# Odd tiles of the layer norms on ScalarE, and a ternary stage whose rounding is split between ScalarE and VectorE

## The chip, the cores and the metric

The kernel runs on one core of one Trainium2 chip. TensorE multiplies matrices and turns tiles (a transpose is a matmul with the identity), VectorE, ScalarE and GpSimd work on rows, SyncE issues DMAs. Each engine takes its instructions in the order in which the program lists them; semaphores order the engines among each other. The metric is the device time of the whole kernel in microseconds, the median of three runs.

## The reference, cut to what matters

Eight sublayers run over 2048 tokens of 256 columns: four times an attention and a feed-forward part, each added to `x` behind a layer norm.

```
x = x + L0_xattn(layernorm(x), ctx)
x = x + L0_ffn(layernorm(x))          # routed, top 2 of 8 experts
x = x + L1_xattn(layernorm(x), ctx)
x = x + L1_ffn(layernorm(x))          # routed, adds its normed rows too
x = x + L2_xattn(layernorm(x), ctx)
x = x + L2_ffn(layernorm(x))          # expert choice
x = x + L3_xattn(layernorm(x), ctx)
x = x + L3_ffn(layernorm(x))          # ternary weights, 8-bit rows
```

The last one is

```
def weight_quant(w):
    scale = 1.0 / clip(mean(abs(w)), 1e-5)
    return clip(round(w * scale), -1, 1) / scale
def act_quant(x):
    scale = 127.0 / clip(max(abs(x), axis=-1), 1e-5)
    return clip(round(x * scale), -128, 127) / scale
def bitlinear(x, w): return act_quant(x) @ weight_quant(w).T
gate = silu(bitlinear(x, w_gate)); up = bitlinear(x, w_up)
return bitlinear(gate * up, w_down)   # 256 -> 1024 -> 256
```

## The kernel before

The 2048 tokens are 16 tiles of 128 rows. Each sublayer is a stage with its own block of instructions for every engine; a block ends when all engines have ended theirs. `layer_norm` is called at the start of each stage. VectorE computes the moments of all tiles (L208, L212), then the factors on small tiles of 16 columns, with ScalarE's square root between (L259), then normalizes tile by tile (L238); GpSimd takes tiles 6 and 12 (L275). In seven of the stages (in `L1_xattn` for the first four tiles alone) TensorE turns the normed rows (L290), two halves a tile, and ScalarE and VectorE copy the turned batches out of PSUM (L255, L195). In the norm of `L1_ffn` (`add_norm`) VectorE normalizes each tile twice, as `token_rows` (L238) and as `ln_once` (L242), and `ln_once` is added to `x`, tiles 0 to 10 by GpSimd (L279), 11 to 15 by VectorE (L246); GpSimd normalizes none there.

`ternary_ffn` has a preparation and a loop. In the preparation ScalarE sums the absolute values of the three weights (L2718); VectorE rounds and clamps each weight in three passes of 2048 columns (L2774 to L2776), then scales, rounds and clamps the rows `xh` into `xq` (L2784 to L2787). TensorE turns the weights in six lots of eight blocks (L2649), two lots for each weight, into four PSUM banks; ScalarE and VectorE copy the even and the odd lots (L2722, L2790).

The loop goes over the 16 tiles. For tile t TensorE turns `xq` (`turn_x`, L2661), multiplies by the gate and up weights (`gate_up`, L2671), turns the rounded hidden row (`turn_h`, L2680) and multiplies by the down weights (`down`, L2688). ScalarE copies the turned rows (`keep_x`, L2728), applies `silu` (L2735) and copies the turned hidden rows (`keep_h`, L2742). VectorE's `quantize` makes the product `hid` (L2796), its maximum (L2799), the level (L2800 to L2803) and `hq` in three passes (L2804, L2805, L2808); its `add` adds the result to `x` (L2812). The order is written out by hand. In round t of its loop

```
TensorE: gate_up(t), turn_x(t+1), turn_h(t-1), down(t-1)
ScalarE: silu(t), keep_x(t+1), keep_h(t-1)
VectorE: quantize(t), add(t-1)
```

The rounding is done by adding and subtracting the constant MAGIC.

Of the kernel before, what the change touches and what calls it, by code (L numbers as in the profile page):

```python
# [25 lines left out]
P = 128  # L26
# [113 lines left out]
def layer_norm(nc, k, eps, eps_again=None, rows=None, rows_too=False, add_norm=False, results=None, early=None, batches=BATCH):  # L140
# [9 lines left out]
    with ExitStack() as ctx:  # L150
# [7 lines left out]
        once_done = sem("ln_once_done")  # L158
# [10 lines left out]
        BY_POOL = [] if add_norm or batches < BATCH else [6, 12]  # L169
        BY_DVE = [t for t in range(tiles_n) if t not in BY_POOL]  # L170
        ADD_BY_POOL = 11

# [9 lines left out]
        def _(dve):  # L182
# [57 lines left out]
            if add_norm:  # L240
                for t in range(tiles_n):
                    dve.tensor_scalar(once[:, t, :], k.x[:, t, :], moments[:, t, 0:1], rstd[:, t:t + 1],  # L242
                                      ALU.subtract, ALU.mult).then_inc(once_done, 1)
                for t in range(ADD_BY_POOL, tiles_n):
                    dve.wait_ge(once_done, t + 1)
                    dve.tensor_tensor(k.x[:, t, :], k.x[:, t, :], once[:, t, :], ALU.add)  # L246
# [15 lines left out]

        if BY_POOL or add_norm or results is not None:
            @block.gpsimd
            def _(pool):
                if results is not None:
                    for t in range(tiles_n):
                        for n in range(2):
                            pool.indirect_dma_start(out=y[:, t, n, :], out_offset=None, in_=sorted_y,
                                                    in_offset=bass.IndirectOffsetOnAxis(ap=places[:, t, n:n + 1], axis=0))\  # L270
                                .then_inc(gathered[t // BT], 16)
                if BY_POOL:
                    pool.wait_ge(factors_ready, 1)
                for t in BY_POOL:
                    pool.tensor_scalar(result[:, t, :], k.x[:, t, :], moments[:, t, 0:1], factors[:, t:t + 1],  # L275
                                       ALU.subtract, ALU.mult).then_inc(normed_pool, 1)
                for t in range(ADD_BY_POOL if add_norm else 0):
                    pool.wait_ge(once_done, t + 1)
                    pool.tensor_tensor(k.x[:, t, :], k.x[:, t, :], once[:, t, :], ALU.add)  # L279

        if turn:
            @block.tensor
            def _(pe):
                for b in range(batches):
                    for c in range(DC):
                        for t in range(BT):
                            if c == 0:
                                own, what = (BY_POOL, normed_pool) if BT * b + t in BY_POOL else (BY_DVE, normed)
# [2295 lines left out]
def ternary_ffn(nc, k, w_gate, w_up, w_down, out):  # L2584
# [3 lines left out]
    with ExitStack() as ctx:  # L2588
# [19 lines left out]
        gate, hid, hround = sb("gate", [P, 2, FF]), sb("hid", [P, 2, FF]), sb("hid_rounded", [P, FF])  # L2608
        hq, hqT = sb("hq", [P, 2, FF], BF16), sb("hqT", [P, 2, FCH, P], BF16)
        hmax, hlevel, hsc = sb("hid_max", [P, 2]), sb("hid_level", [P, 2]), sb("hid_scale", [P, 2])  # L2610
# [5 lines left out]
        downed, added, stored = sem("downed"), sem("added"), sem("stored")  # L2616
        block = ctx.enter_context(nc.Block())
# [5 lines left out]
        LOTS = len(blocks) // 8  # L2623
# [12 lines left out]
        def _(pe):  # L2636
            pe.wait_ge(summed, 3)
            pe.matmul(k.ps[:, 0, 0:3], k.ones[:], sums[:], start=True, stop=True).then_inc(totalled, 1)
            for lot in range(LOTS):
                pe.wait_ge(ternary, {"gate": 1, "up": 2, "down": 3}[blocks[8 * lot][0]])  # L2640
                if lot >= 4:
                    if lot % 2 == 0:
                        pe.wait_ge(w_kept_act, lot // 2 - 1)
                    else:
                        pe.wait_ge(w_kept_dve, lot // 2 - 1)
                for m in range(8):
                    n, oc, ic = blocks[8 * lot + m]
                    width = D if n != "down" else FF
                    mm = pe.transpose(bank_bf(1 + lot % 4)[:, m * P:(m + 1) * P],  # L2649
                                      tern[n][:, oc * width + ic * P:oc * width + (ic + 1) * P], k.ident_bf[:])  # L2650
                mm.then_inc(w_turned, 1)
            pe.wait_ge(w_kept_act, (LOTS + 1) // 2)
            pe.wait_ge(w_kept_dve, LOTS // 2)

# [28 lines left out]
            def down(t):  # L2683
                pe.wait_ge(hq_kept, t + 1)
                if t >= 2:
# [22 lines left out]
        def turned_lot(lot):  # L2708
            src = bank_bf(1 + lot % 4)
# [3 lines left out]
        def _(act):  # L2713
# [6 lines left out]
            for lot in range(0, LOTS, 2):  # L2720
# [23 lines left out]

            keep_x(0)
            for t in range(TILES + 1):
                if t < TILES:
                    silu(t)
                if t + 1 < TILES:
                    keep_x(t + 1)  # L2750
                if t >= 1:
                    keep_h(t - 1)

        @block.vector
        def _(dve):
# [16 lines left out]
            settle(dve.reciprocal(per_unit[:], unit[:]))  # L2772
            for n, name in enumerate(names):
# [3 lines left out]
                dve.sem_inc(ternary, 1)  # L2777

            settle(dve.tensor_scalar(amax[:], amax[:], 1e-5, None, ALU.max))
            settle(dve.reciprocal(level[:], amax[:]))  # L2780
            settle(dve.tensor_scalar(level[:], level[:], 127.0, None, ALU.mult),
                   dve.tensor_scalar(gsc[:], amax[:], unit[:, 0:1], 1.0 / 127.0, ALU.mult, ALU.mult),
                   dve.tensor_scalar(usc[:], amax[:], unit[:, 1:2], 1.0 / 127.0, ALU.mult, ALU.mult))
            settle(*[dve.tensor_scalar(rounded[:, t, :], xh[:, t, :], level[:, t:t + 1], MAGIC, ALU.mult, ALU.add)  # L2784
                     for t in range(TILES)])
            settle(dve.tensor_scalar(rounded[:], rounded[:], MAGIC, 127.0, ALU.subtract, ALU.min))  # L2786
            dve.tensor_scalar(xq[:], rounded[:], -128.0, None, ALU.max).then_inc(xq_ready, TILES)  # L2787
            for lot in range(1, LOTS, 2):
                dve.wait_ge(w_turned, lot + 1)
                dve.tensor_copy(keep_weights(lot), turned_lot(lot)).then_inc(w_kept_dve, 1)  # L2790

            def quantize(t):
                u = t % 2
                dve.wait_ge(silued, t + 1)
                dve.wait_ge(upped, t + 1)
                dve.scalar_tensor_tensor(hid[:, u, :], k.ps[:, 3:5, :].rearrange("p a n -> p (a n)"), usc[:, t:t + 1],  # L2796
# [5 lines left out]
                       dve.tensor_scalar(hsc[:, u:u + 1], hmax[:, u:u + 1], unit[:, 2:3], 1.0 / 127.0, ALU.mult, ALU.mult))  # L2802
# [7 lines left out]
            def add(t):  # L2810
                dve.wait_ge(downed, t + 1)
                dve.scalar_tensor_tensor(k.x[:, t, :], k.ps[:, 6 + t % 2, :D], hsc[:, t % 2:t % 2 + 1], k.x[:, t, :],  # L2812
                                         ALU.mult, ALU.add).then_inc(added, 1)
# [131 lines left out]
```

## Time and profile before

| what | value |
|---|---|
| median of three runs | 3255.44 us (3250.62 to 3258.41) |
| the profiled execution | 3252.41 us, span 3251.0 us |
| TensorE matmul busy | 2690.5 us, 83% of the span |
| VectorE busy | 2350.0 us, 72% |
| ScalarE busy | 1863.2 us, 57% |
| GpSimd busy | 1293.0 us, 40% |
| mean granted TensorE clock | 0.907 of 2.4 GHz |

The shares are means over stages that have different limits. The last layer norm and the ternary stage take the last 151 us of the span. In the rows, PE is TensorE's matmuls, DVE is VectorE, ACT is ScalarE, POOL is GpSimd. A row of the timeline gives start and duration in us, the engine, the line, the operation, the tile written and the tiles read, the count, and in brackets the idle time of the engine before it and what ended it.

### The profile page before, as it was taken

Reading aid. Unit: us, or ns where it says so; the run is one execution under the profiler, and the core shown is the slowest. Engines: PE = TensorE matmul, PEld = TensorE weight load, DVE = VectorE, ACT = ScalarE, POOL = GpSimd, SP = SyncE. Lnnn points to the kernel's source line nnn. Section 1 sums busy time; section 2 is a strip of 40 time slices with the busy share of each in tenths; the row PEclk is TensorE's granted clock in tenths of the full one; section 3 lists DMA queues with packets and bytes.
Section 4 is the critical chain, followed back from the end, with each engine's and each line's share of the span. In section 5 each row is a group of like instructions: output and inputs, shape, how many; then the busy total and the mean of one; then the engine's idle time right before and its main releaser. Section 6 shows DMA issues by size and latency. Waiting matters only on the chain. (4 is left out here: it accounts for less than half of the span.)

```text
span 3251.0 us, 52485 instructions
## 1 busy us (share of the span) xinstructions
PE 2690.5 (83%) x17556; PEld 2295.1 (71%) x17564; DVE 2350.0 (72%) x4993; ACT 1863.2 (57%) x3896; POOL 1293.0 (40%) x1162
## 2 busy tenths in 40 slices
PE   7749995899999984899569999999437967999936
PEld 4439995677777763899558888888416955888823
DVE  5425664888888873566568888888685755999978
ACT  1116773777777750677347777777133425899923
POOL 0056884532323225688642222222105635444500
PEclk9959997999999995899789999999658988999968
DMA  4016663100000011666400000000014534333010
GB/s 129 26 53 224 223 222 113 44 24 14 17 14 14 14 33 49 210 219 223 142 26 15 15 15 15 15 19 11 26 51 142 129 63 92 65 79 72 8 42 23
DMA packets 174151, 238.10 MB, mean 73 GB/s; under 512 B 27248, under 2 KB 135016, under 8 KB 173952
## 3 DMA queue, kind: packets, MB, share of 16 engines
q1 hardware_dynamic: 149152, 198.23, 20.9%
q0 software_dynamic: 12288, 25.31, 3.2%
q10 hardware_dynamic: 12512, 12.06, 1.1%
q8 instruction: 107, 1.75, 0.2%
q14 instruction: 92, 0.75, 0.1%
HBM read 172.68 MB, written 45.56 MB: 67 GB/s over the span
## 5 line engine op out<-in xcount | busy, mean ns | idle before, releaser
L591 POOL TENSOR_SCALAR probs<-probs,inv 128x512 f32<-128x512 f32 x256 | 178.5, 697 | 407.6 <-DVE inv L808 407.2
L2486 ACT ACTIVATE banks<-banks,bias 128x256 f32<-128x256 f32 (+1 forms) x432 | 191.8, 477 | 253.9 <-PE banks L2408 253.9
L2561 DVE CAST a_hi<-banks 128x512 fp32r<-128x512 f32 x248 | 171.0, 689 | 227.8 <-ACT banks L2486 226.7
L1050 POOL TENSOR_SCALAR probs<-probs,inv 128x1088 f32<-128x1088 f32 x128 | 150.1, 1173 | 460.0 <-DVE inv L1344 460.0
L1528 POOL TENSOR_SCALAR probs<-probs,inv 128x512 f32<-128x512 f32 x256 | 177.5, 694 | 200.9 <-DVE inv L1752 200.9
L803 DVE TENSOR_REDUCE neg_max<-banks 128x1 f32<-128x512 f32 x256 | 175.2, 684 | 83.2 <-PE banks L672 82.0
L1323 DVE TENSOR_TENSOR probsT_lo<-banks,probsT_hi 128x512 fp32r<-128x512 f32 (+1 forms) x320 | 201.3, 633 | 16.1 <-ACT probsT_hi L1243 8.8
L742 ACT ACTIVATE probs<-banks,neg_max 128x512 f32<-128x512 f32 x256 | 176.2, 688 | 46.2 <-DVE neg_max L803 44.4
L1664 ACT ACTIVATE probs<-banks,neg_max 128x512 f32<-128x512 f32 x256 | 178.1, 696 | 18.6 <-DVE neg_max L1747 18.2
L1747 DVE TENSOR_REDUCE neg_max<-banks 128x1 f32<-128x512 f32 x256 | 173.4, 678 | 19.8 <-PE banks L1588 16.5
L1243 ACT ACTIVATE probsT_hi<-banks 128x512 fp32r<-128x512 f32 (+1 forms) x320 | 169.4, 554 | 17.5 <-PE banks L1170 13.6
L2563 DVE TENSOR_TENSOR a_lo<-banks,a_hi 128x512 fp32r<-128x512 f32 x248 | 171.5, 691 | 8.5
L1170 PE MATMUL banks<-ident,probs 128*128 128x128 f32 x1152 | 168.2, 273 | 10.5 <-POOL probs L1050 10.5
L798 DVE TENSOR_TENSOR probsT_lo<-banks,probsT_hi 128x512 fp32r<-128x512 f32 x256 | 173.6, 679 | 2.6 <-ACT probsT_hi L734 0.5
L1742 DVE TENSOR_TENSOR probsT_lo<-banks,probsT_hi 128x512 fp32r<-128x512 f32 x256 | 171.0, 668 | 0.7 <-ACT probsT_hi L1656 0.7
L1170 PEld LDWEIGHTS banks<-ident,probs 128*128 128x128 f32 x1152 | 137.5, 141 | 47.8 <-issue 15.6
L1656 ACT ACTIVATE probsT_hi<-banks 128x512 fp32r<-128x512 f32 x256 | 154.3, 603 | 28.5 <-PE banks L1595 28.5
L734 ACT ACTIVATE probsT_hi<-banks 128x512 fp32r<-128x512 f32 x256 | 151.5, 593 | 24.0 <-PE banks L678 23.9
L2351 POOL TENSOR_TENSOR w_lo<-xT,w_hi 128x1024 fp32r<-128x1024 f32 x52 | 124.9, 2404 | 87.9 <-ACT w_hi L2450 87.9
L1327 DVE TENSOR_REDUCE main_max<-banks 128x1 f32<-128x1024 f32 x128 | 155.4, 1214 | 4.2 <-PE banks L1159 4.1
L1595 PE MATMUL banks<-ident,probs 128*128 128x128 f32 x1024 | 154.5, 273 | 0.4 <-DVEq L1705 0.4
L678 PE MATMUL banks<-ident,probs 128*128 128x128 f32 x1024 | 153.9, 272 | 0.6 <-DVE q_both L771 0.5
(433 smaller groups left out, 9732.1 us busy)
## 6 DMA issues: line engine op xcount, KB each, us to landing
first_raw<-in_L_ffn_W SPq DMA_DIRECT2D x32, 1024.0 KB, 7.1
xT<-in_L_ffn_W SPq DMA_DIRECT2D x30, 1024.0 KB, 6.1
first_raw<-in_L_ffn_fc_w SPq DMA_DIRECT2D x24, 1024.0 KB, 7.1
xT<-in_L_ffn_fc_w SPq DMA_DIRECT2D x22, 1024.0 KB, 6.2
rows<-sorted_x SPq DMA_DIRECT2D x46, 256.0 KB, 2.7
sorted_y<-y ACTq DMA_DIRECT2D x46, 256.0 KB, 3.2
k_hi<-k_hi SPq DMA_DIRECT2D x64, 128.0 KB, 2.4
k_hi<-k_hi SPq DMA_DIRECT2D x32, 256.0 KB, 3.5
```

The costliest lines, as they stand in the source:

```text
L591: pool.tensor_scalar(probs[:, u % PROBS, :], probs[:, u % PROBS, :], inv[:, u % 8:u % 8 + 1], 1.0, ALU.mult, ALU.mult).then_inc(normed, 1)
L742: act.activation(probs[:, u % PROBS, :], k.ps[:, u % S_SETS, :], ACT.Exp, bias=neg_max[:, u % 8:u % 8 + 1], accum_out=den[:, u % 8:u % 8 + ...
L798: dve.tensor_tensor(pT_lo[to], k.ps[:, bank_of(("turn", u)), :].rearrange("p (t q) -> p t q", q=P), pT_hi[to].bitcast(F32), ALU.subtract). ...
L803: dve.tensor_reduce(neg_max[:, u % 8:u % 8 + 1], k.ps[:, u % S_SETS, :], AX.X, ALU.max, negate=True).then_inc(maxed, 1)
L1170: mm = pe.transpose(k.ps[:, bank_of(item), cols], probs[:, v % PROBS, t * P:(t + 1) * P], k.ident[:])
L1323: dve.tensor_tensor(pT_lo[to], src, pT_hi[to].bitcast(F32), ALU.subtract).then_inc(ring_free, 1)
L1528: pool.tensor_scalar(probs[:, u % PROBS, :], probs[:, u % PROBS, :], inv[:, u % 8:u % 8 + 1], 1.0, ALU.mult, ALU.mult).then_inc(normed, 1)
L1664: act.activation(probs[:, u % PROBS, :], k.ps[:, u % S_SETS, :], ACT.Exp, bias=neg_max[:, u % 8:u % 8 + 1], accum_out=den[:, u % 8:u % 8 + ...
L1742: dve.tensor_tensor(pT_lo[to], k.ps[:, bank_of(("turn", u)), :].rearrange("p (t q) -> p t q", q=P), pT_hi[to].bitcast(F32), ALU.subtract). ...
L1747: dve.tensor_reduce(neg_max[:, u % 8:u % 8 + 1], k.ps[:, u % S_SETS, :], AX.X, ALU.max, negate=True).then_inc(maxed, 1)
L2486: op = act.activation(up_of, up_of, act_fn, bias=bias[:, u, f:f + 1])
L2563: dve.tensor_tensor(a_lo[g % RING][:, :EACH * B], up_of, a_hi[g % RING][:, :EACH * B].bitcast(F32), ALU.subtract).then_inc(split_done, 1)
```

## The change

In `layer_norm` the odd tiles are normalized by ScalarE, as `Identity(scale * x + shift)` with a scale and a shift for each row; the shift is one more small VectorE instruction (two where `add_norm` is set). VectorE keeps the even tiles, GpSimd tiles 6 and 12 where it had them. With `add_norm` the odd `ln_once` tiles go to ScalarE too.

In the ternary stage ScalarE scales the rows (`round_x`) and the hidden products (`round_h`), adding MAGIC; VectorE subtracts MAGIC and clamps at 127 in one step (`cut_x`, `cut_h`). The clamp at -128, which a scaled value of at most 127 in size never reaches, is left out. The levels of the rows are computed ahead of the weights. The rows are cut in two halves, the first behind the gate's passes, the second behind the copies of lots 1 and 3. The lots have six banks of their own; those of the down weights (4 and 5) are turned after `gate_up(0)` and copied within the first round of the loop. In round t of the loop

```
TensorE: gate_up(t), [lots 4 and 5 where t = 0], turn_x(t+1), turn_h(t-1), down(t-1)
ScalarE: silu(t), [lot 4], keep_x(t+1), round_h(t), keep_h(t-1)
VectorE: quantize(t), [lot 5], cut_h(t-1), add(t-2)
```

The diff, cut to its core:

```diff
@@ layer_norm
+        BY_ACT = list(range(1, tiles_n, 2))
+        BY_DVE = [t for t in range(tiles_n) if t not in BY_POOL + BY_ACT]
...
+            op = dve.scalar_tensor_tensor(shift[:], moments[:, :, 0], -1.0, factors[:], ALU.mult, ALU.mult)
+            if add_norm:
+                step(op)
+                op = dve.scalar_tensor_tensor(shift_once[:], moments[:, :, 0], -1.0, rstd[:], ALU.mult, ALU.mult)
+            step(op)
             dve.sem_inc(factors_ready, 1)
...
+            act.wait_ge(factors_ready, 1)
+            for t in BY_ACT:
+                act.activation(result[:, t, :], k.x[:, t, :], ACT.Identity, bias=shift[:, t:t + 1],
+                               scale=factors[:, t:t + 1]).then_inc(normed_act, 1)
+            if add_norm:
+                for t in BY_ACT:
+                    act.activation(once[:, t, :], k.x[:, t, :], ACT.Identity, bias=shift_once[:, t:t + 1],
+                                   scale=rstd[:, t:t + 1]).then_inc(once_done_act, 1)
@@ ternary_ffn, TensorE
+                    if t == 0:
+                        pe.wait_ge(w_kept_act, 1 if w is gT else 2)
+                        pe.wait_ge(w_kept_dve, 1 if w is gT else 2)
...
+            for lot in range(4):
+                turn_weights(lot)
             turn_x(0)
             for t in range(TILES + 1):
                 if t < TILES:
                     gate_up(t)
+                if t == 0:
+                    turn_weights(4)
+                    turn_weights(5)
                 if t + 1 < TILES:
                     turn_x(t + 1)
                 if t >= 1:
                     turn_h(t - 1)
                     down(t - 1)
@@ ternary_ffn, ScalarE
+            def round_h(t):
+                u = t % 2
+                act.wait_ge(h_level_ready, t + 1)
+                if t >= 2:
+                    act.wait_ge(hq_ready, t - 1)
+                act.activation(hround[:, u, :], hid[:, u, :], ACT.Identity, bias=magic[:, 0:1],
+                               scale=hlevel[:, u:u + 1]).then_inc(h_rounded, 1)
...
+            for t in range(TILES // 2):
+                round_x(t)
+            keep_lot(0)
+            for t in range(TILES // 2, TILES):
+                round_x(t)
+            keep_lot(2)
             keep_x(0)
             for t in range(TILES + 1):
                 if t < TILES:
                     silu(t)
+                if t == 0:
+                    keep_lot(4)
                 if t + 1 < TILES:
                     keep_x(t + 1)
+                if t < TILES:
+                    round_h(t)
                 if t >= 1:
                     keep_h(t - 1)
@@ ternary_ffn, VectorE
+            def cut_x(part):
+                tiles = slice(part * TILES // 2, (part + 1) * TILES // 2)
+                dve.wait_ge(x_rounded, tiles.stop)
+                dve.tensor_scalar(xq[:, tiles, :], rounded[:, tiles, :], MAGIC, 127.0, ALU.subtract, ALU.min)
...
-                settle(dve.tensor_scalar(hlevel[:, u:u + 1], hlevel[:, u:u + 1], 127.0, None, ALU.mult))
-                settle(dve.tensor_scalar(hround[:], hid[:, u, :], hlevel[:, u:u + 1], MAGIC, ALU.mult, ALU.add))
-                settle(dve.tensor_scalar(hround[:], hround[:], MAGIC, 127.0, ALU.subtract, ALU.min))
+                dve.tensor_scalar(hlevel[:, u:u + 1], hlevel[:, u:u + 1], 127.0, None, ALU.mult).then_inc(h_level_ready, 1)
+            def cut_h(t):
+                u = t % 2
+                dve.wait_ge(h_rounded, t + 1)
                 if t >= 2:
                     dve.wait_ge(hq_turned, t - 1)
-                dve.tensor_scalar(hq[:, u, :], hround[:], -128.0, None, ALU.max).then_inc(hq_ready, 1)
+                dve.tensor_scalar(hq[:, u, :], hround[:, u, :], MAGIC, 127.0, ALU.subtract, ALU.min).then_inc(hq_ready, 1)
-            for t in range(TILES + 1):
+            for t in range(TILES + 2):
                 if t < TILES:
                     quantize(t)
-                if t >= 1:
-                    add(t - 1)
+                if t == 0:
+                    keep_lot(5)
+                if 1 <= t <= TILES:
+                    cut_h(t - 1)
+                if t >= 2:
+                    add(t - 2)
```

## Rows read from the trace of the kernel before

**Rows 1.** The page's first line: span and instructions.
```profile
span 3251.0 us, 52485 instructions
```

**Rows 2.** Busy time by stretch: last norm, preparation, loop; PE, PEld, DVE, ACT, POOL, clock.
```profile
3100.00:3114.00 14.00, 0.00 (x0) 0.00 (x0) 12.83 (x53) 1.50 (x2) 2.65 (x2) 0.64 0.66 225
3114.00:3146.00 32.00, 6.40 (x50) 5.30 (x51) 28.52 (x53) 9.08 (x9) 0.00 (x0) 0.50 0.00 1
3146.00:3252.00 106.00, 65.27 (x408) 37.23 (x416) 89.00 (x160) 40.34 (x49) 0.00 (x0) 0.85 0.06 20
```

**Rows 3.** View by source line: ns least/median/most, first and last start.
```profile
L2796 DVE SCALAR_TENSOR_TENSOR hid<-banks,act_up_scale,gate x16: 1273/1276/1285, 3150.6 to 3238.5; 128x1024 f32<-128x1024 f32 x16
L2808 DVE TENSOR_SCALAR hq<-hid_rounded x16: 693/694/695, 3155.3 to 3243.2; 128x1024 bf16<-128x1024 f32 x16
```

**Rows 4.** Timeline of one tile of the loop, granted clock 1.00.
```profile
3200.73 0.15 DVE L2803 TENSOR_SCALAR hid_level<-hid_level 128x1 f32<-128x1 f32 x1
...
3203.19 0.62 PE L2680 MATMUL banks<-ident_bf,hq 128*128 128x128 bf16 x8 [1.29 <-DVE hq L2808]
...
3203.84 1.02 ACT L2742 ACTIVATE hqT<-banks 128x1024 bf16<-128x1024 bf16 x1 [1.50 <-PE banks L2680]
...
3204.92 1.05 PE L2688 MATMUL banks<-downT,hqT 128*128 128x256 bf16 x8 [1.12 <-ACT hqT L2742]
...
3206.87 1.12 ACT L2735 ACTIVATE gate<-banks,act_gate_scale 128x1024 f32<-128x1024 f32 x1 [2.00 <-PE banks L2671]
```

**Rows 5.** Timeline of an earlier tile, granted clock 0.50 until about 3196.
```profile
3193.10 1.89 PE L2688 MATMUL banks<-downT,hqT 128*128 128x256 bf16 x8 [1.12 <-ACT hqT L2742]
3194.78 1.69 PE L2671 MATMUL banks<-gateT,xqT 128*128 128x512 bf16 x4
...
3197.66 1.28 DVE L2796 SCALAR_TENSOR_TENSOR hid<-banks,act_up_scale,gate 128x1024 f32<-128x1024 f32 x1 [0.19 <-ACT gate L2735]
```

**Rows 6.** Stretches of 2 us in these two tiles, columns as in rows 2.
```profile
3194.00:3196.00 2.00, 2.00 (x8) 0.96 (x7) 1.83 (x7) 0.00 (x0) 0.00 (x0) 0.50 0.00 0
3200.00:3202.00 2.00, 1.84 (x10) 0.78 (x8) 1.83 (x7) 1.04 (x2) 0.00 (x0) 1.00 0.01 2
```

**Rows 7.** Timeline of the end of the loop, granted clock 0.50.
```profile
3243.99 1.03 PE L2680 MATMUL banks<-ident_bf,hq 128*128 128x128 bf16 x8 [2.61 <-DVE hq L2808]
...
3248.07 0.48 DVE L2812 SCALAR_TENSOR_TENSOR x<-banks,hid_scale,x 128x256 f32<-128x256 f32 x1 [3.74 <-PE banks L2688]
```

**Rows 8.** Timeline of the preparation, up to the first product.
```profile
3114.17 1.91 ACT L2718 ACTIVATE gate<-raw_gate 128x2048 f32<-128x2048 f32 x1 [6.70 <-PEq L150]
...
3121.55 1.29 DVE L2774 TENSOR_SCALAR raw_gate<-raw_gate,per_unit 128x2048 f32<-128x2048 f32 x1
...
3125.51 1.29 DVE L2774 TENSOR_SCALAR raw_up<-raw_up,per_unit 128x2048 f32<-128x2048 f32 x1
...
3133.42 0.17 DVE L2779 TENSOR_SCALAR act_max<-act_max 128x16 f32<-128x16 f32 x1
...
3143.34 0.68 DVE L2790 COPY gateT<-banks 128x1024 bf16<-128x1024 bf16 x1
...
3150.57 1.28 DVE L2796 SCALAR_TENSOR_TENSOR hid<-banks,act_up_scale,gate 128x1024 f32<-128x1024 f32 x1 [4.66 <-PE banks L2671]
```

**Rows 9.** View by source line: ScalarE's Identity with a scale for each row.
```profile
L2461 ACT ACTIVATE banks<-banks,cols x92: 527/536/544, 249.5 to 1566.0; 128x256 f32<-128x256 f32 x92
```

**Rows 10.** Timeline: transposes and VectorE's copies of the first norm; VectorE's tiles of the last.
```profile
24.21 6.05 PE L290 MATMUL banks<-ident,ln_result 128*128 128x128 f32 x32 [10.54 <-DVE ln_result L238]
...
28.73 2.47 DVE L195 COPY xT<-banks 128x512 f32<-128x512 f32 x4
...
3108.81 5.06 DVE L238 TENSOR_SCALAR xh<-x,ln_moments,ln_rstd 128x256 f32<-128x256 f32 x14 [0.15 <-DVE ln_rstd L223]
```

**Rows 11.** View by source line: the norm with the addition, VectorE's and GpSimd's part.
```profile
L242 DVE TENSOR_SCALAR ln_once<-x,ln_moments,ln_rstd x16: 401/948/957, 1215.1 to 1226.0; 128x256 f32<-128x256 f32 x16
L279 POOL TENSOR_TENSOR x<-x,ln_once x11: 904/906/967, 1215.6 to 1224.3; 128x256 f32<-128x256 f32 x11
```

More of the change, by code:

```diff
@@ L157, in layer_norm @@
         turn = rows is None or rows_too
-        once_done = sem("ln_once_done")
+        once_done, once_done_act = sem("ln_once_done"), sem("ln_once_done_act")
+        shift, shift_once = (sb("ln_" + n, [P, tiles_n]) for n in ("shift", "shift_once"))
+        normed_act = sem("ln_normed_act")
         chain, var_ready, std_ready = sem("ln_chain"), sem("ln_var_ready"), sem("ln_std_ready")
@@ L168, in layer_norm, with wait_for_once @@
         factors = rstd if rounds == 1 else rboth
-        BY_POOL = [] if add_norm or batches < BATCH else [6, 12]
-        BY_DVE = [t for t in range(tiles_n) if t not in BY_POOL]
+        BY_POOL = [] if add_norm or tiles_n < TILES else [6, 12]
+        BY_ACT = list(range(1, tiles_n, 2))
+        BY_DVE = [t for t in range(tiles_n) if t not in BY_POOL + BY_ACT]
         ADD_BY_POOL = 11
+        def wait_for_once(eng, t):
+            own, done = (BY_ACT, once_done_act) if t in BY_ACT else (BY_DVE, once_done)
+            eng.wait_ge(done, own.index(t) + 1)
         def batch_columns(b, c):
@@ L240, in _ @@
             if add_norm:
-                for t in range(tiles_n):
+                for t in BY_DVE:
                     dve.tensor_scalar(once[:, t, :], k.x[:, t, :], moments[:, t, 0:1], rstd[:, t:t + 1],
@@ L287, in _ @@
                             if c == 0:
-                                own, what = (BY_POOL, normed_pool) if BT * b + t in BY_POOL else (BY_DVE, normed)
+                                own, what = next((o, w) for o, w in ((BY_POOL, normed_pool), (BY_ACT, normed_act), (BY_DVE, normed))
+                                                 if BT * b + t in o)
                                 pe.wait_ge(what, own.index(BT * b + t) + 1)
@@ L2638, in _, with turn_weights @@
             pe.matmul(k.ps[:, 0, 0:3], k.ones[:], sums[:], start=True, stop=True).then_inc(totalled, 1)
[L2639 to L2645, printed above, removed]
+            def turn_weights(lot):
+                pe.wait_ge(*{"gate": (ternary, 1), "up": (ternary, 2), "down": (ternary, 3)}[blocks[8 * lot][0]])
                 for m in range(8):
@@ L2648, in _ @@
                     width = D if n != "down" else FF
-                    mm = pe.transpose(bank_bf(1 + lot % 4)[:, m * P:(m + 1) * P],
+                    mm = pe.transpose(bank_bf(LOT_BANKS[lot])[:, m * P:(m + 1) * P],
                                       tern[n][:, oc * width + ic * P:oc * width + (ic + 1) * P], k.ident_bf[:])
                 mm.then_inc(w_turned, 1)
-            pe.wait_ge(w_kept_act, (LOTS + 1) // 2)
-            pe.wait_ge(w_kept_dve, LOTS // 2)
             def turn_x(t):
@@ L2708, in turned_lot @@
         def turned_lot(lot):
-            src = bank_bf(1 + lot % 4)
+            src = bank_bf(LOT_BANKS[lot])
             return src.rearrange("p (f d) -> p f d", d=D) if blocks[8 * lot][0] == "down" else src
@@ L2719, in _, with round_x, keep_lot @@
                                accum_out=sums[:, n:n + 1]).then_inc(summed, 1)
-            for lot in range(0, LOTS, 2):
+            def round_x(t):
+                act.activation(rounded[:, t, :], xh[:, t, :], ACT.Identity, bias=magic[:, 0:1],
+                               scale=level[:, t:t + 1]).then_inc(x_rounded, 1)
+            def keep_lot(lot):
                 act.wait_ge(w_turned, lot + 1)
@@ L2772, in _ @@
             settle(dve.reciprocal(per_unit[:], unit[:]))
+            settle(dve.tensor_scalar(amax[:], amax[:], 1e-5, None, ALU.max))
+            settle(dve.reciprocal(level[:], amax[:]))
+            settle(dve.tensor_scalar(level[:], level[:], 127.0, None, ALU.mult),
+                   dve.tensor_scalar(gsc[:], amax[:], unit[:, 0:1], 1.0 / 127.0, ALU.mult, ALU.mult),
+                   dve.tensor_scalar(usc[:], amax[:], unit[:, 1:2], 1.0 / 127.0, ALU.mult, ALU.mult))
+            dve.sem_inc(levels, 1)
+            def cut_x(part):
+                tiles = slice(part * TILES // 2, (part + 1) * TILES // 2)
+                dve.wait_ge(x_rounded, tiles.stop)
+                dve.tensor_scalar(xq[:, tiles, :], rounded[:, tiles, :], MAGIC, 127.0, ALU.subtract, ALU.min)                   .then_inc(xq_ready, TILES // 2)
             for n, name in enumerate(names):
@@ L2777, in _, with keep_lot @@
                 dve.sem_inc(ternary, 1)
[L2779 to L2788, printed above, removed]
+                if n == 0:
+                    cut_x(0)
+            def keep_lot(lot):
                 dve.wait_ge(w_turned, lot + 1)
                 dve.tensor_copy(keep_weights(lot), turned_lot(lot)).then_inc(w_kept_dve, 1)
+            keep_lot(1)
+            keep_lot(3)
+            cut_x(1)
             def quantize(t):
```

34 lines of the change are left out of this document (24 added, 10 removed).

## The prediction

> **What bounds the kernel now.** I read the time by stage first. The edit with the most instructions is in the ternary stage, so I cut the end of the span into the last layer norm, the preparation of weights and rows, and the loop over 16 tiles [rows 1, 2]. In the preparation (32 us) VectorE is busy 28.5 us: it is the bound. In the loop (106 us) VectorE is busy 89 us and TensorE 65 us. The view by source line gives the loop's pace: 16 products `hid` start between 3150.6 and 3238.5, so one tile takes 87.9/15 = 5.86 us [rows 3]. VectorE's 89 us make 5.56 us of work for a tile, so before the change VectorE sets the loop. Then the timeline of one tile. What matters for the change is the second thing this timeline shows: the path beside VectorE. After `hq` is written, TensorE turns it (0.62 us), ScalarE copies it (1.02), TensorE runs `down`, and only behind `down`, in its own order, `gate_up` of the tile after next; ScalarE's `silu` starts 2.0 us after its copy ended and waits for exactly that [rows 4]. This path costs 4.9 us at full clock and runs beside VectorE's next `quantize`, so it hides.
>
> **The loop, the term that decides.** The change takes three of VectorE's passes (scale, subtract, clamp; about 0.7 us each) out of `quantize(t)`, gives the first to ScalarE and leaves one, `cut_h`. VectorE's work on a tile falls by two passes and their gaps, to some 4.3 us. But `cut_h(t-1)`, which writes `hq`, now stands behind `quantize(t)` in VectorE's order. Follow the queues. `quantize(t)` waits for `silu(t)`. `cut_h(t-1)` is behind it on VectorE. TensorE's `turn_h(t-1)` waits for `cut_h(t-1)`; ScalarE's `keep_h(t-1)` waits for `turn_h(t-1)`; `down(t-1)` waits for `keep_h(t-1)`; `gate_up(t+1)` is queued behind `down(t-1)` on TensorE; `silu(t+1)` waits for its first half, and `quantize(t+1)` for `silu(t+1)`. Before, `turn_h(t-1)` needed a `hq` that was finished before `quantize(t)` began. Now the two paths that lay beside each other lie one behind the other, in every tile. The new period is their sum:
>
> - start of `hid` to the level's end: 3197.66 [rows 5] to 3200.73 + 0.15 [rows 4], 3.22 us.
> - `cut_h`: one such pass, 0.69 [rows 3], and 0.1 for the two hand-overs at its ends.
> - `turn_h` with its hand-over: 3203.19 to 3203.84, 0.65 [rows 4].
> - `keep_h` with its hand-over: 3203.84 to 3204.92, 1.08.
> - start of `down` to the next `hid`, clock at 2.4 GHz: 3204.92 to 3206.87, then 1.12 for `silu` and 0.03, 3.10.
>
> That is 8.84 us at full clock. The scaling on ScalarE, `round_h(t)`, starts with `cut_h(t-1)` and ends beside `turn_h(t-1)`: I price it at the copy's 1.02 us plus 0.1 for each per-row operand (the step from 1.02 to the 1.12 of `silu`, which has one [rows 4]), 1.2 us, against 1.4 us of cover. If it took 1.5, the tile would get 0.1 us longer.
>
> The clock adds to it. In the old loop the granted clock fell to 0.50 (1.2 GHz) after TensorE had paused for about 1.1 us around a lone `turn_h`, and stayed there through `down` and `gate`; a tile later it was 1.00 again [rows 6]. In such a tile start of `down` to the next `hid` takes 3193.10 to 3197.66, 4.56 us [rows 5]: the period would be 10.3. In the new loop TensorE pauses far longer: nothing from the end of `turn_x(t+1)` to `turn_h(t-1)`, some 3.5 us, and again 1.1 us during `keep_h`. So I expect the low clock in `down` and `gate` of every tile, recovered by the end of `up`. `turn_h` itself takes 0.62 at full clock and 1.03 at the low one [rows 7]; both occur after such a pause, so I take the middle, 10.5. With everything at the low clock `gate` and `up` take 1.69 each behind 1.68 of `down` [rows 5], 5.1 instead of 4.56, and the period is 11.3.
>
> Tile 0 to tile 1 has no `cut_h` in it and stays near 5.9. Loop: 5.9 + 14 x 10.5 = 152.9, for 87.9 before: **+65.0 us** (+41.8 with 8.84, +76 with 11.3).
>
> **The tail.** Before, from the last `hid` to the end of the last addition: 3238.5 to 3248.07 + 0.48, 10.05 us [rows 3, 7]. After it stands: level 3.22, `cut_h(14)` 0.8, then tile 14 and tile 15 one behind the other through `turn_h`, `keep_h` and `down` (for tile 14 0.85 + 1.08 + 1.85, for tile 15 1.0 + 1.08 + 1.9), and 0.5 for the addition, less where the clock is up: 9.8 to 12.3, I take 11.5. **+1.4.**
>
> **The preparation.** The first scaling on VectorE starts 3121.55 - 3114.17 = 7.38 us into the block, behind ScalarE's three sums of absolute values, which stay [rows 8]. Then after the change: five small level instructions 1.0; the gate's three passes 3.96 (3121.55 to 3125.51); `cut_x(0)`, one pass over 2048 columns, at most a third of that, 1.3; up 3.96; down 3.96; the copy of lot 1, 0.68. That is 22.2. `gate_up(0)` waits for this copy; at the low clock gate and up take 3.4, so `hid(0)` starts at about 25.8; `cut_x(0)` may wait for ScalarE's first eight scalings, 8 x 0.5 = 4.0 from 8.4 on, up to 0.3: 26.0. Before it was 3150.57 - 3114.17 = 36.4. The down lots, now turned after `gate_up(0)`, lie beside `hid(0)` and its maximum. **-10.4** (-9.5 to -10.7). What is late next is VectorE's nine passes over the weights, as before.
>
> **The layer norms.** ScalarE's row of this size: 0.54 us with one per-row operand [rows 9]; with two 0.63 alone, overlapped in a row some 0.5; bounds 0.45 and 0.63. The last norm had 14 tiles on VectorE, 5.06 us [rows 10]. Now VectorE has six (2.2) and ScalarE eight (3.6 to 5.0) behind one more small instruction (0.2): gain 0.5, between -0.2 and 1.2. In the five full norms whose rows are then turned, TensorE's 32 transposes last 6.05 us, and VectorE's copies followed its normalizing (from 28.73, 2.47 us, 0.9 behind TensorE's last transpose [rows 10]). The copies now start early, but the last one still follows the last transpose: 0.25 each, between -0.2 and 0.5, sum 1.2; the short norm of four tiles comes to nothing. The norm with the addition has 16 results and 16 `once` tiles on VectorE; `once` takes 0.40 alone and 0.95 beside GpSimd's additions, of which eleven take 0.91 each [rows 11]. Eight of each leave VectorE (8 x 0.36 and 8 x 0.40 to 0.95, so 6 to 10 us less), 0.4 of small instructions come, but GpSimd's eleven additions, 10.0 us, still end before VectorE's last five can run free: 4.5, between 2 and 8. **-6.2** together.
>
> On this one place the Trainium skill has a say: SBUF — State Buffer, "Who interferes with whom", holds that VectorE in its two-port modes and GpSimd lock each other out for a whole instruction while ScalarE waits for nobody. By that rule the tiles given to ScalarE also free GpSimd, the gain of this norm would be some 6 instead of 4.5, and the sum 1.5 us lower.
>
> **The sum.** The profiled execution took 3252.41 with a span of 3251.0 [rows 1], 3.0 below the median of the runs shown (3255.44, from 3250.62 to 3258.41). 3252.4 - 6.2 - 10.4 + 65.0 + 1.4 = 3302.2; as the median lies a little above the profiled execution, I forecast **3303 us**.
>
> **The rivals.**
> The clock stays up: the same chain, period 8.84. For it: most tiles of the old loop ran at 1.00 with pauses of over 1 us [rows 6]. Against it: the pauses triple. 3303 - 14 x 1.66 - 1.7 in the tail = 3278. Chance 0.10.
> The clock stays down in all of the tile: period 11.3 and a tail of 12.3, 3303 + 11.2 + 0.8 = 3315. For it: TensorE is idle for nearly half of the period. Against it: the burst of `down`, `gate` and `up` lasts as long as the bursts in which the old loop's clock came back. Chance 0.14. The Trainium skill (TensorE: Matmul & The Clock Gate, "HAM oscillation — how this bites in real kernels") describes a kernel in which every burst starts at half clock after a wait; that pattern here is my forecast or this rival, not the one before.
> The other side, faster: the chain is not closed, because `gate_up(t+1)` gets done before `down(t-1)`, and VectorE's 4.3 us and a hand-over set the period. 14 x (4.4 - 5.9) = -21, with the tail at 0: 3252 - 6 - 10 - 21 = 3215. It decides as soon as the period is below 7.1 (where 14 x 1.2 us eat the 16.6 gained ahead of the loop). For it: VectorE is the busiest engine and loses 1.4 us a tile. Against it: each tile of the old timeline shows `silu` waiting for matmuls that follow `down` [rows 4]. Chance 0.05.
> ScalarE reloading its table twice a tile for the new function would fall into its waits for the level and for `gate_up`; it moves nothing.
>
> **Chances and range.** Forecast 0.68, clock up 0.10, clock down 0.14, chain open 0.05, other periods around 7 us 0.03. About 0.2% (6.5 us) is what a measurement can tell from no change. Faster 0.05, the same 0.02, slower 0.93. The range takes in the periods 8.84 and 11.3 with the bounds of the norms and the preparation (some 6 us each way): 3272 to 3321.
>
> **What would show it.** The page of the changed kernel: `hid` every 10 to 11 us, VectorE and ScalarE idle in each tile, VectorE before `hid` waiting for `silu` or TensorE, ScalarE's `silu` waiting for `gate`, TensorE's `turn_h` waiting some 3.5 us for `cut_h`, low clock at each `down`; `hid(0)` about 26 us into its block; the add norm 4 to 5 us shorter. A period under 7.1 us, or a `turn_h(t-1)` that runs before the level of tile t is ready, would make the prediction wrong.

## The result and the profile after

The changed kernel takes 3309.12 us (median of four runs, 3306.38 to 3309.88), the kernel before 3256.05 (3250.62 to 3258.41) beside it: ratio 1.0163, 95% interval 1.015 to 1.0176, slower by 53 us. The forecast was 3303 in 3272 to 3321. The profiled execution of the changed kernel took 3309.85 us, 57.4 more than that of the kernel before. From the two traces, term by term (starts and ends of the same instructions in both):

| term | before | after | difference | forecast |
|---|---|---|---|---|
| preparation, first ScalarE sum to `hid(0)` | 36.4 | 26.2 | -10.2 | -10.4 |
| loop, first `hid` to last `hid` | 87.9 | 156.2 | +68.3 | +65.0 |
| tail, last `hid` to the end of the last addition | 10.1 | 12.3 | +2.2 | +1.4 |
| eight layer norms | 134.4 | 124.7 | -9.7 | -6.2 |
| the other seven stages behind their norms | | | +6.6 | 0 |

The sum, 57.2, is the difference of the two executions to 0.2 us. The first line of the page, which answers to [rows 1]:

```profile
span 3308.4 us, 52511 instructions
```

The view by source line, for the product `hid` (which answers to [rows 3]), for `cut_h` and for ScalarE's `round_h` (line, least/median/most ns, first and last start, then the engine's idle time before the line in us and times, and who waited for the line):

```profile
L2866 DVE SCALAR_TENSOR_TENSOR hid<-banks,act_up_scale,gate x16: 1283/1284/1285, 3137.3 to 3293.5; 128x1024 f32<-128x1024 f32 x16
its engine sat idle before it (us, times) until:
  ACT gate L2769: 93.1, 15
...
L2885 DVE TENSOR_SCALAR hq<-hid_rounded x16: 683/694/696, 3146.0 to 3298.1; 128x1024 bf16<-128x1024 f32 x16
...
who waited for it (us, times):
...
  PE banks L2702: 61.9, 15
...
L2784 ACT ACTIVATE hid_rounded<-hid,magic,hid_level x16: 1240/1241/1242, 3140.6 to 3296.8; 128x1024 f32<-128x1024 f32 x16
```

`hid` starts 16 times between 3137.3 and 3293.5; without the first interval of 5.5 us the period, the time from one `hid` to the next, is 10.76 (10.15 to 11.45) against 5.86 before [rows 3]. VectorE stands idle for 93 us ahead of `hid`, waiting for `silu`; TensorE waits 4.1 us (61.9/15) in each tile for `hq`. No engine is the bound any more. Busy time of the loop's inner tiles (columns as in [rows 2]; PE, PEld, DVE, ACT, POOL, clock), where VectorE works 53 of 143 us and TensorE 76:

```profile
3150.00:3293.00 143.00, 76.12 (x350) 40.63 (x348) 53.38 (x104) 48.77 (x53) 0.00 (x0) 0.69 0.04 12
```

The timeline of one tile of the changed kernel, the chain alone (start, duration, engine, line; brackets: idle time of the engine before it, and what ended it):

```profile
3200.45 0.15 DVE L2873 TENSOR_SCALAR hid_level<-hid_level 128x1 f32<-128x1 f32 x1
3200.53 0.69 DVE L2885 TENSOR_SCALAR hq<-hid_rounded 128x1024 bf16<-128x1024 f32 x1
3200.64 1.24 ACT L2784 ACTIVATE hid_rounded<-hid,magic,hid_level 128x1024 f32<-128x1024 f32 x1 [2.89 <-DVE hid_level L2873]
...
3201.28 1.03 PE L2702 MATMUL banks<-ident_bf,hq 128*128 128x128 bf16 x8 [3.96 <-DVE hq L2885]
...
3202.35 1.02 ACT L2776 ACTIVATE hqT<-banks 128x1024 bf16<-128x1024 bf16 x1 [0.47 <-PE banks L2702]
...
3203.43 1.89 PE L2713 MATMUL banks<-downT,hqT 128*128 128x256 bf16 x8 [1.12 <-ACT hqT L2776]
...
3205.11 1.77 PE L2693 MATMUL banks<-gateT,xqT 128*128 128x512 bf16 x4
...
3206.72 1.03 PE L2693 MATMUL banks<-upT,xqT 128*128 128x512 bf16 x4
...
3206.92 1.11 ACT L2769 ACTIVATE gate<-banks,act_gate_scale 128x1024 f32<-128x1024 f32 x1 [3.55 <-PE banks L2693]
...
3208.07 1.28 DVE L2866 SCALAR_TENSOR_TENSOR hid<-banks,act_up_scale,gate 128x1024 f32<-128x1024 f32 x1 [6.45 <-ACT gate L2769]
```

Read each bracket to its releaser: from `hid` at 3208.07 back over `silu`, `gate`, `down`, `keep_h`, `turn_h` and `cut_h` to the level of 3200.45 there is no other work of the chain beside it. In [rows 4] the same `turn_h` ran beside VectorE's next `quantize`; here it follows it. TensorE enters `turn_h` after 3.96 us of idleness and runs it, `down` and most of `gate` at 1.2 GHz (1.03, 1.89, 1.77); only `up` is wholly back at 2.4 GHz (1.03). Not every tile gets that far: in the tile whose `hid` comes 11.45 us after the one before, `up` too runs at 1.2 GHz (granted clock 0.50 there):

```profile
3234.74 1.89 PE L2713 MATMUL banks<-downT,hqT 128*128 128x256 bf16 x8 [1.12 <-ACT hqT L2776]
3236.43 1.91 PE L2693 MATMUL banks<-gateT,xqT 128*128 128x512 bf16 x4
3238.13 1.91 PE L2693 MATMUL banks<-upT,xqT 128*128 128x512 bf16 x4
```

### The profile page after: what moved, and what is told of

Read it like the earlier page. It is cut to its first block and busy times, and to the rows that moved or that the text cites. A ratio compares the mean times of both kernels' runs of the same rounds, so it can differ in the third digit from the quotient of the medians.

```text
span 3308.4 us, 52511 instructions
## 1 busy us (share of the span) xinstructions
PE 2715.8 (82%) x17564; PEld 2309.7 (70%) x17564; DVE 2297.2 (69%) x4888; ACT 1924.5 (58%) x3994; POOL 1293.4 (39%) x1163
## 5 line engine op out<-in xcount | busy, mean ns | idle before, releaser
L1192 PE MATMUL banks<-ident,probs 128*128 128x128 f32 x1152 | 168.9, 274 | 10.1 <-POOL probs L1072 10.1
L2373 POOL TENSOR_TENSOR w_lo<-xT,w_hi 128x1024 fp32r<-128x1024 f32 x52 | 124.7, 2400 | 91.4 <-ACT w_hi L2472 91.4
```

Of the source, the lines that this page charges most:

```text
L1192: mm = pe.transpose(k.ps[:, bank_of(item), cols], probs[:, v % PROBS, t * P:(t + 1) * P], k.ident[:])
```

## The experiments

Ten kernels. All ratios are to the kernel before, run on the same chip. The theory under test is the forecast's: a chain closed by orders written into three engines' programs, plus the low clock that the chain's own pauses bring on. The rival for the slowdown: the cost of the ScalarE work itself, or the norms.

**Which half of the change.** `e6_ternary_only` is the kernel before with the changed ternary stage; `e5_norms_only` the kernel before with the changed layer norms.

> The ternary stage of the change with the layer norms of before. Theory: the loss is all in this stage, +68 in the loop, +2 in the tail, -10 in the preparation: 60 us above before, ratio 1.0185 (1.0165 to 1.0205). Rival: the whole change lost through the norms as well, then it is 1.016 or less here.

> The layer norms of the change with the ternary stage of before (the last norm, which that stage calls, is new too). The two traces show the eight norms' blocks 9.7 us shorter in sum, but 6.6 us more in stages the change does not touch. Theory: the 6.6 us are the spread of these stages from run to run, the norms' gain is real: about 10 us below before, ratio 0.997 (0.995 to 0.999). Rival: a norm that ends earlier shifts its gain into the stages behind it (loads, the clock), and little is left: ratio 0.999 to 1.001, and the same stages long again in this trace.

The ternary stage alone: 3316.58 us, 1.0183 (1.0168 to 1.0199). The norms alone: 3249.15, 0.9976 (0.9965 to 0.9987). So all of the loss lies in the ternary stage, and the norms gain 7 to 8 us. Of the 6.6 us in the stages between, 3.0 were in L2_xattn behind its norm. In the trace of e5 that stage is long again by as much, while L0_ffn, L1_xattn and L1_ffn are within 0.3 us of the kernel before: the expectation's theory holds for these three, its rival for L2_xattn.

**VectorE's order, ScalarE's order, both.** `e1_cut_first`, `e2_keep_first` and `e3_both` change the changed kernel by order alone; e3 has both edits.

```diff
 VectorE (e1, e3)
-                if t < TILES:
-                    quantize(t)
                 if 1 <= t <= TILES:
                     cut_h(t - 1)
+                if t < TILES:
+                    quantize(t)
 ScalarE (e2, e3)
-                if t < TILES:
-                    round_h(t)
                 if t >= 1:
                     keep_h(t - 1)
+                if t < TILES:
+                    round_h(t)
```

> The changed kernel with VectorE's cut_h(t-1) moved ahead of quantize(t); ScalarE's order stays (round_h(t) ahead of keep_h(t-1)). Theory of the closed chain: it stays closed through ScalarE, because keep_h(t-1) now waits behind round_h(t), which waits for the level of tile t. Period: level 3.2 + hand-over 0.1 + round_h 1.24 + keep_h 1.08 + down to next hid 4.6 = 10.2 us, against the 10.76 measured; 14 periods bring 8 us, so about 3301 (3295 to 3309). Rival, VectorE's order alone makes the loss: period 5.3 to 6, about 3236.

> The changed kernel with ScalarE's keep_h(t-1) moved ahead of round_h(t); VectorE's order stays (cut_h(t-1) behind quantize(t)). Theory of the closed chain: still closed through VectorE, round_h falls beside down; period 10.7 us as now, 3309 (3303 to 3313). Rival, ScalarE waiting in round_h ahead of its copy makes the loss: period 5.3 to 6, about 3236.

> Both moves: cut_h(t-1) ahead of quantize(t) on VectorE and keep_h(t-1) ahead of round_h(t) on ScalarE. Theory: now turn_h(t-1) and keep_h(t-1) run beside quantize(t) again, as before the change; VectorE waits for round_h: level 3.2 + 0.1 + 1.24 + cut_h 0.75 = 5.3 us, up to 6 where the clock is low; 14 periods bring about 70 us: 3236 (3228 to 3245). Rival, the scaling on ScalarE and the low clock cost the time wherever they stand in the order: period stays over 8.8 us, 3280 or more.

Measured: e1 3302.65, 1.0144 (1.0127 to 1.0161), period 10.31; e2 3311.08, 1.0177 (1.016 to 1.0194), period 10.90; e3 3236.37, 0.9941 (0.9925 to 0.9958), period 5.67. Either edit alone leaves the chain closed, as the other engine's queue closes it again: in e1 `cut_h(t-1)` and `turn_h(t-1)` are early, but `keep_h(t-1)` stands behind `round_h(t)`, which waits for the level of tile t. Both together open it. The work is the same in all four kernels, instruction for instruction; 73 us lie between the orders. So the loss was the order (with the low clock that came with it), not the work given to ScalarE. The timeline of e1, where the wait is seen in ScalarE's bracket and in TensorE's 5 us:

```profile
3180.18 1.24 ACT L2784 ACTIVATE hid_rounded<-hid,magic,hid_level 128x1024 f32<-128x1024 f32 x1 [2.82 <-DVE hid_level L2873]
...
3181.33 1.00 ACT L2776 ACTIVATE hqT<-banks 128x1024 bf16<-128x1024 bf16 x1
...
3182.38 1.89 PE L2713 MATMUL banks<-downT,hqT 128*128 128x256 bf16 x8 [4.99 <-ACT hqT L2776]
```

**TensorE's order.** `e4_gate_ahead` leaves VectorE's order and puts `gate_up(t+1)` ahead of `turn_h(t-1)` and `down(t-1)`, and `silu(t+1)` ahead of `round_h(t)` (the new order of a round; the lines that it replaces and the start of the loop are left out):

```diff
 TensorE
+                if t + 1 < TILES:
+                    gate_up(t + 1)
+                if t + 2 < TILES:
+                    turn_x(t + 2)
                 if t >= 1:
                     turn_h(t - 1)
                     down(t - 1)
 ScalarE
+                if t + 1 < TILES:
+                    silu(t + 1)
+                if t + 2 < TILES:
+                    keep_x(t + 2)
                 if t < TILES:
                     round_h(t)
                 if t >= 1:
                     keep_h(t - 1)
```

> VectorE's order of the changed kernel stays; TensorE does gate_up(t+1) ahead of turn_h(t-1) and down(t-1), and ScalarE silu(t+1) ahead of round_h(t) and keep_h(t-1). Theory: the chain is opened at its other end, hid(t+1) no longer waits for down(t-1); only every second tile is tied (about 9 us for two tiles), and VectorE's 4.4 us of work set the period, 4.5 to 5.3; about 3225 (3216 to 3236). Rival, the hand-overs between ScalarE and VectorE or the low clock cost the time: period over 8.8 us, 3280 or more.

3242.0 us, 0.9964 (0.9951 to 0.9976): faster than before, but a miss; the period is 6.06, not the expected one. The timeline of e4 says why:

```profile
3181.19 1.11 ACT L2770 ACTIVATE gate<-banks,act_gate_scale 128x1024 f32<-128x1024 f32 x1 [2.00 <-PE banks L2693]
...
3182.20 0.38 ACT L2763 ACTIVATE xqT<-banks 128x256 bf16<-128x256 bf16 x1
...
3182.46 1.24 ACT L2785 ACTIVATE hid_rounded<-hid,magic,hid_level 128x1024 f32<-128x1024 f32 x1
3183.59 1.02 ACT L2777 ACTIVATE hqT<-banks 128x1024 bf16<-128x1024 bf16 x1
...
3184.67 1.05 PE L2713 MATMUL banks<-downT,hqT 128*128 128x256 bf16 x8 [2.10 <-ACT hqT L2777]
...
3186.62 1.11 ACT L2770 ACTIVATE gate<-banks,act_gate_scale 128x1024 f32<-128x1024 f32 x1 [2.00 <-PE banks L2693]
```

ScalarE's four instructions run one after the other, then `down` waits for the last of them, `gate` is queued behind `down`, and the next `silu` waits for `gate`: a second chain, from ScalarE round to ScalarE, 5.43 us at full clock (3181.19 to 3186.62). In other tiles, of 6.5 to 7.2 us, the granted clock is 0.75 to 0.78: TensorE waits 1.8 to 2.1 us for `keep_h`, and parts of `down`, `gate` and `up` run at 1.2 GHz. My expectation had taken VectorE as the next bound and had not followed ScalarE's queue.

**Both ways out.** `e9_deep` runs TensorE further ahead, so that no matmul that ScalarE waits for stands behind a fresh `keep_h`. Everything else is the changed kernel. The orders of a round, in short:

```diff
 TensorE, for t in range(-3, TILES + 1)
+                turn_h(t - 1); turn_x(t + 3); down(t - 1); up(t + 2); gate(t + 3)
 ScalarE, for t in range(-3, TILES + 1)
+                round_h(t); keep_h(t - 1); silu(t + 2); keep_x(t + 3)
```

> VectorE's order of the changed kernel; TensorE does turn_h(t-1), turn_x(t+3), down(t-1), up(t+2), gate(t+3) and ScalarE round_h(t), keep_h(t-1), silu(t+2), keep_x(t+3), so that no engine waits in its order for a result of the same round. Theory: what was left in the version with gate_up ahead was the same kind of chain through ScalarE's order (silu, keep_x, round_h, keep_h, then down and gate, 5.4 us); with it gone VectorE's work sets the period, 4.4 to 4.8 us: about 3220 (3212 to 3232). Rival, the hand-overs or the clock hold it at 5.4 or more: 3236 or more.

3218.03 us, 0.9874 (0.9859 to 0.9889): it beats both kernels. Its period is 4.26 us, which is VectorE's work on a tile (the 4.3 us that the prediction worked out), and the clock stays up. Busy time of 60 us of its loop, columns as above:

```profile
3145.00:3205.00 60.00, 44.55 (x345) 28.48 (x350) 56.89 (x114) 46.95 (x53) 0.00 (x0) 1.00 0.09 30
```

So the split of the rounding does pay what it saves on VectorE, once VectorE is the bound.

**How much of the period is the clock.** The chain at full clock was worked out as 8.84 us. `e8_filler` gives TensorE idle products between `turn_x(t+1)` and `turn_h(t-1)`; `e10_filler_two` more of them there, and five between `turn_h(t-1)` and `down(t-1)`. They write free PSUM banks and are read by nobody.

```diff
+                if 1 <= t < TILES:
+                    for n in range(12):    # e10: 16
+                        pe.matmul(k.ps[:, 5, :], k.ident_bf[:], gT[:, 0, :BANK], start=True, stop=True)
                 if t >= 1:
                     turn_h(t - 1)
+                    if t + 1 < TILES:      # e10 alone
+                        pe.wait_ge(xq_kept, t + 2)
+                        for n in range(5):
+                            pe.matmul(k.ps[:, 0, :], k.ident_bf[:], gT[:, 0, :BANK], start=True, stop=True)
                     down(t - 1)
```

> The changed kernel with 12 matmuls of 512 columns into the unused PSUM bank of turn_h between turn_x(t+1) and turn_h(t-1); their results are read by nobody. They take 2.6 us of TensorE's 3.6 us pause at 2.4 GHz. Theory: the order closes the chain (8.84 us at full clock) and the low clock adds the other 1.9 us of the 10.76: with the clock held up the period is 8.8 to 9.2, 3309 - 14 x 1.8 = 3284 (3278 to 3292). Rival, the low clock costs nothing because the chain's other parts hide it: period 10.7, 3309 or, as the matmuls delay turn_h, more.

> The changed kernel; in each round 1 to 15 TensorE multiplies 16 times 512 columns into PSUM bank 5 between turn_x(t+1) and turn_h(t-1), and (rounds 1 to 14) 5 times 512 columns into bank 0 between turn_h(t-1) and down(t-1); the products are read by nobody. Theory (the two short pauses at a lone turn_h drop the clock, and the low clock in down and gate is all of the difference between the loop's period and its full-clock sum): with both pauses filled, turn_h takes 0.62, down 1.05, gate 0.83, and the period comes to 8.8 to 9.1 us; 14 x (9.0 - 10.76) - 1 = -26, some 3284 us, ratio 1.0085 to the kernel before. Rival 1 (the clock follows how much of the whole period TensorE works, or falls whatever stands in the pauses): down stays at 1.89 and the period at 10.2, 3300 us, ratio 1.0135. Rival 2 (the filler itself is put on the chain, as it runs at the low clock): period over 11, 3313 us or more.

e8 took 3300.19 us, 1.013 (1.0115 to 1.0146), period 10.28 (10.24 in the later tiles): a miss. e10 took 3278.13, 1.006 (1.0043 to 1.0076), period 8.73 in 12 of 14 tiles: the theory's case, some 6 us below the expected time. TensorE's timeline in e8, and then in e10:

```profile
3203.60 2.75 PE L2729 MATMUL banks<-gateT,ident_bf 128*128 128x512 bf16 x12
3207.87 0.62 PE L2702 MATMUL banks<-ident_bf,hq 128*128 128x128 bf16 x8 [1.52 <-DVE hq L2888]
3209.61 1.89 PE L2713 MATMUL banks<-downT,hqT 128*128 128x256 bf16 x8 [1.11 <-ACT hqT L2779]
```

```profile
3209.31 0.62 PE L2702 MATMUL banks<-ident_bf,hq 128*128 128x128 bf16 x8 [0.66 <-DVE hq L2892]
...
3209.76 1.24 PE L2735 MATMUL banks<-gateT,ident_bf 128*128 128x512 bf16 x5
...
3211.04 1.05 PE L2713 MATMUL banks<-downT,hqT 128*128 128x256 bf16 x8
```

In e8 the clock is still up in `turn_h`, but idle times of 1.52 and 1.11 us lie before and after it, and `down` runs at 1.2 GHz. In e10 0.66 us are left of the first and 0.04 of the second (3209.76 + 1.24 to 3211.04); `down` takes 1.05, `gate` follows at 2.4 GHz, and the chain runs at 8.73 us, 0.1 below the prediction's sum. Of the changed kernel's 10.76 us, 8.73 are the chain and 2.0 the clock.

**Where the norms' gain is given back.** From the square root in its norm to that of the next stage, L2_xattn took 657.5 us in the kernel before and 659.5 to 660.3 wherever all the new norms were in. (The times in the following expectation, 699.8 and 702.3, count from some 42 us ahead of the square root; their difference is the same.) `e11_two_norms_back` is e9 with the norms of L2_xattn and L2_ffn as before the change (`BY_ACT` empty, no shift).

> The kernel with the chain opened and gate and up run ahead (e9_deep), with the layer norms of L2_xattn and L2_ffn put back as they were before the change (ScalarE normalizes no tiles there); the other six norms keep ScalarE. From square root to square root, the L2_xattn stage took 699.8 us with the old norms and 702.3 with the new, the L2_ffn stage 373.8 and 375.1. Theory (what the new norms give back comes from these two norms themselves, in the work that follows them): 699.8 and 373.7, so about 3.8 us less than e9_deep's 3218, some 3214, ratio 0.986. Rival (it comes from elsewhere, for instance from where the instructions lie or from what the stage before left): 702.5 and 375, and the time stays at 3218, ratio 0.9875.

3215.99 us, 0.9871 (0.9855 to 0.9888), not to be told from e9. L2_xattn: 662.1 us, with the old norm. The theory fell for this stage (for L2_ffn, 374.3 lies between its two cases and decides nothing). Laid beside the kernel before, TensorE's instructions one by one from the square root on, e11 is 0.4 us late at 30 us, 3.0 late at 41 us, stays so for 594 us and loses another 1.5 in the last 3 us of the stage, which were not taken apart. The changed kernel goes from 0.2 early to 2.4 late at the same place, and keeps it to the stage's end. TensorE before, and then in e11, the same matmuls:

```profile
1678.08 0.40 PE L1158 MATMUL banks<-k_hi,q_both 128*128 128x512 f32 x1
...
1678.64 0.65 PE L1108 MATMUL banks<-wv,own_context 96*64 96x128 f32 x4
1679.22 0.66 PE L1098 MATMUL banks<-own_context,wk 96*128 96x64 f32 x4
```

```profile
1674.17 0.63 PE L1181 MATMUL banks<-k_hi,q_both 128*128 128x512 f32 x1
...
1675.15 1.12 PE L1131 MATMUL banks<-wv,own_context 96*64 96x128 f32 x4
1676.20 1.12 PE L1121 MATMUL banks<-own_context,wk 96*128 96x64 f32 x4
```

The granted clock is 1.00 there before, and 0.50 in e11 and in the changed kernel; 2.6 us are lost there. What is given back in L2_xattn is thus TensorE's clock falling at a place where it had not fallen, and it needs no new norm in that stage. What shifts the fall is not settled; nor are the other stages' differences between the first two traces (+1.5, +1.15, +0.9, +0.75 and -0.7 us), which I did not take apart.

## Why the prediction held, and where its terms were off

The mechanism is the one forecast, and the marks that it named for the loop are there: `hid` every 10 to 11 us, VectorE waiting for `silu`, `silu` for `gate`, `turn_h` for `cut_h` (4.1 us, said 3.5), the low clock at `down`. e3 shows that the order closes the chain, e10 that the chain at full clock is worth what the sum said, 8.73 for 8.84. The total came within 6 us partly by luck, as misses of both signs met. Four steps missed:

- **The clock in the loop.** The forecast had the low clock "recovered by the end of `up`" and priced the start of `down` to the next `hid` at 4.56 us. Over the 14 intervals behind the first this part took 4.79 on average: 4.4 to 4.8 in ten of them, 5.2 to 5.4 in the other four, where `gate` (1.91) and all or most of `up` (1.73 to 1.91) ran at 1.2 GHz. That is 3.2 us of loop. `turn_h` with its hand-over took 0.97 on average (1.07 in most tiles, 0.66 in three), where the middle between the two clocks gives 0.86: another 1.6. The level and `cut_h` (3.93 for 4.01) and the first interval (5.5 for 5.9) gave 1.6 back. The loop came out 3.3 us longer than forecast, and the tail 0.8.
- **The norm with the addition**: -6.3 us from its first instruction to the next block, for -4.5. The step that failed was that GpSimd's eleven additions would still end before VectorE's last five run. The timelines of VectorE and GpSimd there, before and then after, and the view by source line of GpSimd's additions after:

```profile
1215.09 11.27 DVE L242 TENSOR_SCALAR ln_once<-x,ln_moments,ln_rstd 128x256 f32<-128x256 f32 x16
...
1215.57 9.67 POOL L279 TENSOR_TENSOR x<-x,ln_once 128x256 f32<-128x256 f32 x11 [29.44 <-DVE ln_once L242]
...
1226.28 1.75 DVE L246 TENSOR_TENSOR x<-x,ln_once 128x256 f32<-128x256 f32 x5
1227.95 2.47 DVE L195 COPY xT<-banks 128x512 f32<-128x512 f32 x4
```

```profile
1214.17 4.90 DVE L255 TENSOR_SCALAR ln_once<-x,ln_moments,ln_rstd 128x256 f32<-128x256 f32 x8
1214.67 0.96 POOL L300 TENSOR_TENSOR x<-x,ln_once 128x256 f32<-128x256 f32 x1 [27.28 <-DVE ln_once L255]
...
1216.14 9.27 POOL L300 TENSOR_TENSOR x<-x,ln_once 128x256 f32<-128x256 f32 x10 [0.51 <-ACT ln_once L279]
1218.99 1.75 DVE L259 TENSOR_TENSOR x<-x,ln_once 128x256 f32<-128x256 f32 x5
...
1220.66 2.47 DVE L202 COPY xT<-banks 128x512 f32<-128x512 f32 x4
```

```profile
L300 POOL TENSOR_TENSOR x<-x,ln_once x11: 719/722/2451, 1214.7 to 1224.7; 128x256 f32<-128x256 f32 x11
```

  VectorE's five additions now run beside GpSimd's and its copies end at 1223.1; GpSimd's last addition ends the norm at 1225.4. Before, VectorE ended it at 1230.4. The forecast's sentence on the Trainium skill (SBUF — State Buffer, "Who interferes with whom") gave about 6 for this norm, and the measured gain is nearer to that than to my 4.5. Of the freeing of GpSimd the trace shows a part: the six additions that run behind VectorE's took 0.72 us each, against 0.91 beside VectorE's passes before [rows 11]. One addition took 2.45 us (1218.87 to 1221.33); VectorE's five additions lie inside it. With that one, and 0.5 us of waiting for ScalarE, the eleven span 10.7 us, against 9.7 before.
- **The other norms**: -3.4 us, for -1.7. Half of it is no work saved: in L3_xattn TensorE's 32 transposes took 5.03 us instead of 7.09, at a mean granted clock of 0.73 instead of 0.54. ScalarE's eight tiles of 0.5 us each came as priced (4.04), the last norm gained 0.9 (said 0.5).
- **The stages in between**, +6.6 us, were not in the sum at all.

`round_h` took 1.24 us for the 1.2 priced and ended, at 3201.88 in the tile above, beside `turn_h`, as said; it costs the chain nothing. ScalarE loaded its table once in this stage, at 3131.3 us, and not in the loop. The preparation came within 0.2 us (26.2 for 26.0), though the terms listed for `hid(0)`, 22.2 and 3.4, make 25.6 and not the 25.8 that was written. Against the profiled execution the misses add up to +3.3 + 0.8 + 0.2 - 3.5 + 6.6 = +7.4: 3302.2 forecast, 3309.85 measured. The time lies as near to the rival "the clock stays down in all of the tile" (11.3, 3315) as to the forecast, and without the 6.6 us from other stages it would lie at the forecast. The period lies nearer to the forecast's 10.5: `down` to `hid` was as long as the rival had it in four intervals of the 14 (periods of 11.2 to 11.45), and in the other ten the clock was back at 2.4 GHz by the end of `up`.

On the clock, the forecast said the Trainium skill (TensorE: Matmul & The Clock Gate, "HAM oscillation — how this bites in real kernels") describes kernels in which every burst starts at half clock after a wait. The trace agrees for `down`: each of the 16 runs at 1.2 GHz (1.89). It does not for three of the 16 `turn_h`, which ran at 2.4 GHz (0.62) behind waits of over 4 us.

## What to carry to other kernels

When a step is split between two engines, follow every engine's queue once round: an instruction that waits for tile t, put ahead of one that tile t+1 depends on, makes two parallel paths into one, whatever work is saved (here 1.4 us of VectorE's work a tile saved, 4.9 us lost). Mending one queue shows nothing while another closes the same loop; e1 alone was worth 6.5 us, e2 alone nothing, both together 73. And price a chain at both clocks: here the pauses that the chain made came with 2.0 us of low clock a tile.

## What was not expected of the hardware

In e8, idle times of 1.52 and 1.11 us lay around a lone `turn_h`, and `down` ran at 1.2 GHz in tile after tile, although TensorE had worked at full clock up to the first of them; with 0.66 and 0.04 us the clock stayed up (e10). In the kernel before, idle times of 1.07 to 1.29 and 1.12 us left `down` at full clock in six of the ten inner tiles that had both, and in four it fell. And the clock can fall at a new place far from any edit: 2.6 us in L2_xattn, in a stage whose own instructions were as before (e11).
